# A two-layer perceiver block on one core: another front order, a rounded value and output fold, and query folds in column pairs

### What does this kernel compute?

```python
def layer0(x, ctx):                                   # x 8x64x512, ctx 8x256x128
    # 16 heads of 32, causal, the first 64 rows of ctx as context
    qp = x_normed @ Wq.T
    k, v = split(ctx @ Wkv_expand.T)
    x = x + softmax(mask(q @ k.T / sqrt(32))) @ v @ Wout.T
    # self attention with one head: only products of weights are used
    qkv -> Wqk = Wq_ @ Wk_.T,  Wvo = Wv_ @ o_proj
    ...                                               # then a ternary MLP
def layer1(x, ctx):
    # 16 heads; the query of head h in latent space
    W3[h] = Wq1[h].T @ (w_kc_q[h] @ W_qr[h])          # 512 x 64
    qr = x_normed @ W3[h];   qp = qr @ W_kr[h].T      # scores of qp with the rotated context
    ...                                               # then a state-space mixer and an expert MLP
```

### What was edited?

The inputs come in another order (keys' half of `kv0` first, `wq` in four pieces). TensorE does all four key products first and takes scores of group 0 right after the first query block. ScalarE and VectorE get other orders in the front. `Wvo` is made as three products of rounded parts: ScalarE rounds the high part in two copies of 128x2048 ahead of the exponential of the last group, GpSimd subtracts the low part. In layer 1 the fold of queries of groups 1 to 3 puts the small weight on TensorE's columns, two heads in two column halves, and transposes the result; the products `qp` of two heads are issued alternately. The diff, cut:

```diff
-            sp.dma_start(x3[:, 0, :], a["x"].rearrange("(t p) d -> t p d", p=P)[0]).then_inc(x_in[0], 16)
-            sp.dma_start(KVRAW[:, :], a["kv0"]).then_inc(kv0_in, 16)
-            for t in range(1, T):
+            sp.dma_start(KVRAW[:, 0:1024], a["kv0"][:, 0:1024]).then_inc(kv0_in, 16)
+            sp.dma_start(ident, a["consts"][:, 0:128]).then_inc(ident_in, 16)
+            for t in range(T):
                 sp.dma_start(x3[:, t, :], a["x"].rearrange("(t p) d -> t p d", p=P)[t]).then_inc(x_in[t], 16)
-            sp.dma_start(CONST[:, 0:465], a["consts"]).then_inc(consts_in, 16)
-            sp.dma_start(STG[:, 0:2048], a["wq"]).then_inc(wq_in, 16)
+            sp.dma_start(STG[:, 0:512], a["wq"][0]).then_inc(wq_in[0], 16)
+            sp.dma_start(KVRAW[:, 1024:1536], a["kv0"][:, 1024:1536]).then_inc(wv0_in, 16)
+            for m in range(1, KC):
+                sp.dma_start(STG[:, 512 * m:512 * (m + 1)], a["wq"][m]).then_inc(wq_in[m], 16)
+            sp.dma_start(CONST[:, 128:465], a["consts"][:, 128:465]).then_inc(consts_in, 16)
             sp.dma_start(CONST[:, 896:1152], a["ssm"]).then_inc(ssm_in, 16)
             sp.dma_start(STG[:, 4096:8192], a["fold_qk"]).then_inc(fold0_in[0], 16)
             sp.dma_start(STG[:, 2048:4096], a["wout"]).then_inc(wout_in, 16)
             sp.dma_start(KVROT[:, :], a["kv1"][:, 2048:4096]).then_inc(kv1_in, 16)
             sp.dma_start(ROPE[:, :], a["kv1"][:, 4096:4608]).then_inc(kv1_in, 16)
-            sp.wait_ge(wq_split_rest, 1)
-            sp.wait_ge(wq_split, 1)
+            sp.wait_ge(wq_split_rest, 2)
+            sp.wait_ge(wq_split, 2)
             sp.wait_ge(wout_split, 1)
             sp.dma_start(STG[:, 0:4096], a["fold_vo"]).then_inc(fold0_in[1], 16)
...
+            def tokens(t):
+                pe.wait_ge(normed, t + 1)
+                to_features("T0", t, lambda j: n0[:, t, P * j:P * (j + 1)])
+
             keys0(0)
             keys0(1)
+            keys0(2)
+            pe.wait_ge(ident_in, 16)
+            tokens(0)
+            keys0(3)
+            for t in range(1, T):
+                tokens(t)
+            pe.wait_ge(wv0_in, 16)
             context_values0(0)
-            pe.wait_ge(consts_in, 16)
-            for t in range(T):
-                pe.wait_ge(normed, t + 1)
-                to_features("T0", t, lambda j: n0[:, t, P * j:P * (j + 1)])
             context_values0(1)
-            context_values0(2)
-            context_values0(3)
-            pe.wait_ge(wq_split, 1)
-            pe.wait_ge(wq_split_rest, 1)
             for t in range(T):
                 pe.wait_ge(*emptied(("T0", t)))
...
-            fold_vo = lambda n: fold0("Wvo", n, STG[:, 0:4096], fold0_in[1])
+            def fold_vo(n):
+
+                if n == 0:
+                    pe.wait_ge(vo_high, 2)
+                    pe.wait_ge(vo_low, 1)
+                o = begin(("Wvo", n))
+                parts_ = (WQO[:, 0:4096], VOL[:, :])
+                for k in range(KC):
+                    last = three(o[:, :], [w[:, 512 * k + P * n:512 * k + P * (n + 1)] for w in parts_],
+                                 [w[:, 2048 + 512 * k:2048 + 512 * (k + 1)] for w in parts_], k == 0, k == KC - 1)
+                filled(("Wvo", n), last)
+
             queries0(0)
+            context_values0(2)
+            pe.wait_ge(consts_in, 16)
+            scores0(0)
             queries0(1)
-            scores0(0)
-            keys0(2)
+            context_values0(3)
+            scores0(1)
             queries0(2)
-            scores0(1)
-            keys0(3)
+            probs0_transposed(0)
             queries0(3)
-            probs0_transposed(0)
             scores0(2)
...
+            def features_by_pair(g, i):
+
+                if i == 0:
+                    pe.wait_ge(*emptied(("w12", g)))
+                o = begin(("wt", g, i))
+                for h in (2 * i, 2 * i + 1):
+                    r = R1 * (h % 2)
+                    last = pe.matmul(o[r:r + R1, :], w12[:, R1 * h:R1 * (h + 1)], wq1[:, h, :], start=True, stop=True)
+                filled(("wt", g, i), last)
+
+            def pair_transposed(g, i):
+                pe.wait_ge(*emptied(("wt", g, i)))
+                to_features("w3", (g, i), lambda j: wt[:, i, P * j:P * (j + 1)])
...
-            def queries_in_context(g, h):
-
-                pe.wait_ge(*emptied(("qr", g, h // 2)))
-                o = begin(("qp", g, h))
-                r = slice(R1 * (h % 2), R1 * (h % 2) + R1)
-                last = three(o[:, :], [kr[r, s, 2 * g + h // 2, :] for s in (0, 1)],
-                             [qr[r, s, h // 2, :] for s in (0, 1)], True, True)
-                filled(("qp", g, h), last)
+            def queries_in_context(g, i):
+
+                pe.wait_ge(*emptied(("qr", g, i)))
+                for h in (2 * i, 2 * i + 1):
+                    begin(("qp", g, h))
+                for n, (s, m) in enumerate(((0, 0), (0, 1), (1, 0))):
+                    for h in (2 * i, 2 * i + 1):
+                        r = slice(R1 * (h % 2), R1 * (h % 2) + R1)
+                        last = pe.matmul(psum(("qp", g, h))[:, :], kr[r, s, 2 * g + i, :], qr[r, m, i, :],
+                                         start=(n == 0), stop=(n == 2))
+                        if n == 2:
+                            filled(("qp", g, h), last)
...
+            key_blocks(0, (0,))
+            centred(0)
+            key_blocks(0, (1,))
+            centred(1)
+            centred(2)
+            high_tile("T0", 0, xt_high)
+            centred(3)
+            for t in range(1, T):
                 high_tile("T0", t, xt_high)
-            key_blocks(0)
-            key_blocks(1)
+            key_blocks(0, (2, 3))
             act.wait_ge(zeroed, 2)
             value_blocks(0)
...
             queries_out0(0)
+            key_blocks(1)
             value_blocks(1)
+            queries_out0(1)
             value_blocks(2)
-            queries_out0(1)
+            exp0(0)
             value_blocks(3)
+            queries_out0(2)
+            probs_out0(0)
+            key_blocks(2)
+            queries_out0(3)
+            exp0(1)
+            key_blocks(3)
             act.wait_ge(wout_in, 16)
             act.copy(WQO[:, 4096:6144], STG[:, 2048:4096]).then_inc(wout_high, 1)
-            exp0(0)
-            key_blocks(2)
-            queries_out0(2)
-            key_blocks(3)
-            queries_out0(3)
-            probs_out0(0)
-            exp0(1)
             out0(0)
...
             probs_out0(1)
             exp0(2)
             out0(1)
+            act.wait_ge(fold0_in[1], 16)
+            for i in (0, 1):
+                act.copy(WQO[:, 2048 * i:2048 * (i + 1)], stg4[:, i, :]).then_inc(vo_high, 1)
             probs_out0(2)
             exp0(3)
...
+            query_high(0)
+            query_low(0)
             for t in range(T):
                 low_tile("T0", t, xt_high, t + 1)
+            for m in range(1, KC):
+                query_high(m)
+            query_low(1)
...
             fold_low("Wqk", 0)
             softmax0_divide(2)
             softmax0_shift(3)
+            softmax0_divide(3)
             fold_low("Wqk", 1)
-            softmax0_divide(3)
             mixer_rates()
...
+            pool.wait_ge(vo_high, 2)
+            pool.wait_ge(*full(("O", G0 - 1, 1)))
+            for s in pieces(4096):
+                if s.start == 3072:
+                    pool.wait_ge(*full(("TO", T - 1)))
+                last = pool.tensor_tensor(VOL[:, s], STG[:, s], WQO[:, s].bitcast(F32), ALU.subtract)
+            last.then_inc(vo_low, 1)
```

More of the change, by code:

```diff
@@ L55, in psum_plan @@
 def psum_plan():
-    order = [("T0", 0), ("T0", 1), ("K", 0), ("K", 1), ("T0", 2), ("T0", 3)] + [("V", p) for p in range(4)]
     S = lambda g: [("S", g, 0), ("S", g, 1)]
@@ L60, in psum_plan @@
     O = lambda g: [("O", g, 0), ("O", g, 1)]
-    order += [("q", 0), ("q", 1)] + S(0) + [("K", 2), ("q", 2)] + S(1) + [("K", 3), ("q", 3)] + PT(0) + S(2) + O(0)
-    order += [("Wqk", 0)] + PT(1) + S(3) + O(1) + [("Wqk", 1)] + PT(2) + [("Wqk", 2)] + O(2) + PT(3) + [("Wqk", 3)] + O(3)
+    front = [(("K", g), g) for g in range(G0)] + [(("T0", t), 4 + t) for t in range(T)]
+    front += [(("V", 0), 4), (("V", 1), 5), (("q", 0), 6), (("V", 2), 7), (("S", 0, 0), 0), (("S", 0, 1), 4), (("q", 1), 1)]
+    front += [(("V", 3), 6), (("S", 1, 0), 5), (("S", 1, 1), 0), (("q", 2), 4), (("PT", 0, 0), 1), (("PT", 0, 1), 7), (("q", 3), 6)]
+    front += [(("S", 2, 0), 2), (("S", 2, 1), 5), (("O", 0, 0), 0), (("O", 0, 1), 4)]
+    order = []
+    order += [("Wqk", 0)] + PT(1) + S(3) + O(1) + [("PT", 2, 0), ("Wqk", 1), ("PT", 2, 1), ("Wqk", 2)] + O(2) + PT(3) + [("Wqk", 3)] + O(3)
     order += [("TO", t) for t in range(T)] + [("y0", t) for t in range(T)] + [("Wvo", 0), ("Wvo", 1)]
@@ L72, in psum_plan @@
     order += [("w12", 1), ("T3", T - 1), ("wo2", 0, 0), ("wo2", 0, 1), ("qr", 0, 0), ("qr", 0, 1)]
-    order += [("qp", 0, h) for h in range(HG)] + [("w3", 1, 0)]
```

(117 more changed lines are left out.)

### What does the profiler show before the change?

The page is one execution under the profiler, slowest core; times in us unless marked ns, Lnnn a source line. Parts: engine busy times, 40 slices in busy tenths (PEclk is TensorE's granted clock), DMA queues, the critical chain, the costliest instruction groups (busy, mean ns, idle before and its releaser), DMA issues.

```text
span 569.4 us, 7788 instructions
## 1 busy us (share of the span) xinstructions
PE 540.6 (95%) x2922; PEld 432.5 (76%) x2922; DVE 361.5 (63%) x732; ACT 273.2 (48%) x507; POOL 153.5 (27%) x178
## 2 busy tenths in 40 slices
PE   5999999999799999999999989989999999999997
PEld 2665666867688877789889868779987877777785
DVE  4588379968879995555475379878766343454400
ACT  4975303368757345553363464534245544563200
POOL 5140200220738014211111115300022433596000
PEclk9999899999999999999999999999999999999999
DMA  8440142170060130600420020301005341110001
GB/s 349 193 148 1 45 177 105 44 295 2 0 251 38 32 126 1 249 1 2 157 94 1 1 92 1 139 2 52 1 1 184 135 151 57 57 46 1 2 37 38
DMA packets 7381, 47.09 MB, mean 83 GB/s; under 512 B 816, under 2 KB 1072, under 8 KB 4272
## 3 DMA queue, kind: packets, MB, share of 16 engines
q1 hardware_dynamic: 7344, 46.59, 21.7%
HBM read 45.54 MB, written 1.05 MB: 82 GB/s over the span
## 4 chain that ended last, share of the span: by engine, by line
PE 60%; DVE 27%; ACT 7%; issue 4%; DMA 1%; SPq 0%; POOL 0%; DVEq 0%; ACTq 0%
PE bank L470 12%; PE bank L472 10%; PE bank L471 10%; PE bank L559 3%; PE bank L684 2%; DVE STG L1900 2%; PE bank L809 2%; PE bank L1022 2%; PE bank L1021 2%; PE bank L1020 2%; PE bank L772 2%; PE bank L733 2%; DVE CONST L1583 2%; DMA STG<-in_wq 1%; PE bank L481 1%
## 5 line engine op out<-in xcount | busy, mean ns | idle before, releaser
L2023 POOL TENSOR_SCALAR PW<-PW,CONST 128x256 f32<-128x256 f32 x64 | 30.0, 482 | 119.5 <-DVE CONST L1800 109.5
L1962 POOL TENSOR_TENSOR RING<-STG,RING 128x512 fp32r<-128x512 f32 (+1 forms) x27 | 31.7, 1200 | 78.2 <-DVE NX L1477 39.8
L1900 DVE TENSOR_TENSOR STG<-STG,bank 128x512 f32<-128x512 f32 x33 | 22.5, 682 | 33.1 <-ACT STG L1387 33.0
L1424 DVE TENSOR_TENSOR PTW<-bank,PTW 128x512 fp32r<-128x512 f32 x32 | 22.1, 690 | 32.8 <-ACT PTW L1091 32.8
L470 PE MATMUL bank<-XT,RING 128*128 128x512 f32 (+1 forms) x104 | 38.3, 368 | 2.3 <-DVE STG L1900 1.4
L1319 ACT ACTIVATE PW<-bank,CONST 128x256 f32<-128x256 f32 x32 | 15.2, 475 | 51.4 <-DVE CONST L1787 51.4
L1991 POOL TENSOR_SCALAR STG<-STG,CONST 128x512 f32<-128x512 f32 x24 | 19.6, 839 | 75.1 <-DVE CONST L1591 75.1
L471 PE MATMUL bank<-XT,RING 128*128 128x512 f32 (+1 forms) x104 | 37.2, 357 | 0.0
L472 PE MATMUL bank<-XT,RING 128*128 128x512 f32 (+1 forms) x104 | 37.1, 357 | 0.0
L684 PE MATMUL bank<-FCT,XT 128*128 128x512 f32 x128 | 31.5, 397 | 0.7 <-ACT HB L1225 0.5
L712 PE MATMUL bank<-PJT,HT 128*128 128x512 f32 x128 | 30.4, 394 | 0.3 <-issue 0.3
(11 more groups left out here) (311 smaller groups left out, 1601.3 us busy)
## 6 DMA issues: line engine op xcount, KB each, us to landing
STG<-in_queries SPq DMA_DIRECT2D x4, 2176.0 KB, 8.4
STG<-in_mlp SPq DMA_DIRECT2D x11, 704.0 KB, 4.2
STG<-in_values SPq DMA_DIRECT2D x4, 1280.0 KB, 6.3
STG<-in_fc SPq DMA_DIRECT2D x4, 1024.0 KB, 5.9
STG<-in_pj SPq DMA_DIRECT2D x4, 1024.0 KB, 4.9
STG<-in_fold_qk SPq DMA_DIRECT2D x1, 2048.0 KB, 12.1
STG<-in_fold_vo SPq DMA_DIRECT2D x1, 2048.0 KB, 7.4
WDF<-in_wd SPq DMA_DIRECT2D x2, 1024.0 KB, 7.6
```

Of the source, the lines that this page charges most:

```text
L1424: dve.tensor_tensor(dst, psum(x)[:, :] if src is None else src, high.bitcast(F32), ALU.subtract).then_inc(*freed(x))
L1900: dve.tensor_tensor(hh[k % 2], sg[k % 2], bank[bank_of[x] + 1][:, :], ALU.mult).then_inc(*freed(x))
L1962: last = pool.tensor_tensor(dst[:, s], raw[:, s], high[:, s].bitcast(F32), ALU.subtract)
L2023: last = pool.tensor_scalar(pw[:, b % 4, i, :], pw[:, b % 4, i, :], mxs[:, u + 4 + i:u + 5 + i], 1.0, ALU.mult, ALU.mult)
```

### How fast was the old version?

| what | value |
| --- | --- |
| median of 3 runs | 569.3 us (568.92 to 570.93) |
| the profiled execution, time / span | 571.33 us / 569.4 us |
| TensorE (PE) busy | 540.6 us, 95% |
| VectorE (DVE) / ScalarE (ACT) / GpSimd (POOL) busy | 63% / 48% / 27% |
| granted TensorE clock | 0.997 of full speed |
| chain that ended last, by engine | PE 60%, DVE 27%, ACT 7%, issue 4% |
| transfer of `fold_vo`, 2 MB, issue to landing | 7.4 us |
| four transposes of 128x128 in the attention of layer 1 | 0.60 us from first start to last end, the next product 0.35 us after their start |

### Did it help?

Slower: a run takes 0.51% more time than it did.

The kernel after took 572.8 us (median of 4, 571.39 to 573.78) against 569.23 before: ratio 1.0051, interval 1.0031 to 1.0071 (the quotient of the two medians is 1.0063, inside that interval). It is slower by 3.6 us, where 5.8 us less were forecast.

A forecast was written before the change was run, and what follows sets the result against it. The prediction took TensorE (95% busy) to bound the kernel nearly everywhere. Front -0.5, value and output fold -2.5, layer 1 -2.4 and tail -0.4 summed to -5.8 us, giving 563.5 us, range 557.5 to 567.5.

The forecast's parts named there:

- The start comes 4 us earlier: Front: first query block at about 12.7 us instead of 16.70, 4 us earlier; softmax starts about 5 us earlier.
- Most of it is lost again, the front nets -0.5 us (-4 to +2): Front: fold_vo arrives near 50 us, last exponential near 55 instead of 53.15; net -0.5 us (-4 to +2).
- The rounded Wvo gives -2.5 us: Value and output fold: 48 rounded products take 11.2 us where 16 plain ones take 13.75, -2.5 us.
- Column halves give -2.4 us: Layer 1, query folds: about -1 us for each of three groups, less small waits, -2.4 us.
- Alternating the heads of qp gives nothing: Layer 1, products qp: two heads already start side by side, so issuing them alternately gains nothing.
- The tail gives -0.4 us: Tail of the kernel: a gain of 0.4 us.
- The strongest way to slower: Front and layer 1: fold_vo at 53, low part delays Wvo, column halves run serially; about 573 us; chance of slower 0.05.

### Why was the prediction wrong?

The forecast was 563.5 us; 572.8 was measured, slower than before.

**The main cause.** ScalarE works through its list in order, and the change put the two rounding copies of fold_vo (the 2 MB of weights from which Wvo is made), with the wait for its arrival, ahead of the last probability copies and the last softmax exponential, while it pushed back the copy of wout on which the request of fold_vo depends. fold_vo arrived at 53.7 us, ScalarE had idled 7.57 us for it, the last exponential began at 58.42 us instead of 53.15, and TensorE, which needed the probability copies, stood still for 6.69 us before 58.10. With nothing but the wout copy moved forward, so that fold_vo was requested at 34.58 instead of 44.98 us, the kernel took 564.2 us: 8.6 us less. With the two copies and their wait alone moved behind the exponential it took 565.4. Two independent edits of the same wait remove the loss, and a third kernel without the rounded fold took 564.6.

The Trainium skill (Perfetto Trace Analysis, Tensor Engine Instruction (MATMUL, LD_WEIGHTS)) calls ScalarE, VectorE and GpSimd strict first-in, first-out engines. This trace agrees: the exponential's input was made by 50.62 us and it ran at 58.42, behind the copies.

**Point by point.**

- *The start comes 4 us earlier.* In kind right, in size too large: the first query block began 2.5 us earlier (14.17 for 16.70), the first scores 4.4 us. At the last exponential 2.5 us of that are left even without any wait for fold_vo (50.62 in the kernel that makes Wvo by plain products, for 53.15 before).
- *Most of it is lost again, the front nets -0.5 us (-4 to +2).* This is the step that failed. The mechanism was named: late wout copy, GpSimd's low part, the transfer, two copies ahead of the exponential. The size was not: the forecast had fold_vo arriving near 50 and the exponential near 55. It left out the 1.91 us of the wout copy itself (the copy began at 36.95, as forecast) and took 7.4 us for a transfer that needed 8.73; the arrival was at 53.74 and the exponential at 58.42. It also counted nothing for the clock. TensorE, out of work from 51.4 to 58.1 us, came back at half speed: from the value products at 58.10 to the last group's transposes at 64.87 it needed 6.77 us, and the same work 4.36 us (51.06 to 55.42) with the wout copy moved forward, 2.4 us less. By the traces y0 began 4.1 us later than before; the traced execution of before had itself lost about 1.7 us at a granted clock of 0.58 (an estimate from 4 us at that clock), which most of its executions do not, so against those it is about 5.8 us later. The one part of this step that came as forecast is VectorE's fold behind the last division: from the last exponential to its division it is 2.64 us (58.42 to 61.06) for 3.70 (53.15 to 56.85), 1.1 us back.
- *The rounded Wvo gives -2.5 us.* This missed too. The fold did get shorter (half of it 5.44 us for 6.87), but TensorE gave nearly all of it back, most of it in two waits of about 1.1 us each for VectorE's normalisation of the last token tile: from y0's first product to the product behind Wvo it took 26.75 us before and 26.67 after. VectorE's reductions, which come next in the chain, began 0.7 us earlier relative to y0 (31.30 us after it instead of 31.99). Once the wait for fold_vo was gone, plain and rounded Wvo differed by 0.4 us (564.6 and 564.2).
- *Column halves give -2.4 us.* Only about -0.4: after stood 3.5 us behind before where the folds of layer 1 begin and 3.1 us behind them. The halves did run side by side, and read from start to start the engine's own time shrank: in group 2 the two stretches took 3.41 us before (the 1.9 us each in the forecast are lengths of rows, which overlap what follows), and now the four products 1.86 (1.72 were forecast) and the eight transposes 0.84 (0.7). Groups 2 and 3 gained 0.5 us each, but group 1 lost 0.6: its shorter products ended sooner, and TensorE then waited 1.18 us (for 0.20 before) for VectorE's low parts of `qp`. With the old folds alone put back the kernel took 573.7 us, 0.9 more, and that wait was 0.31 us.
- *Alternating the heads of qp gives nothing.* Right: 0.90 us for a pair both times.
- *The tail gives -0.4 us.* It gave more, 1.2 us (from 3.1 us behind to 1.9). TensorE's waits past 125 us for VectorE's low parts of the context (`CC`), value (`WO`) and query (`QP`) operands (total in us, times, longest), before and then after:

```profile
PE bank L470 <- DVE CC L1424: 2.4, 3, 1.6
...
PE bank L470 <- DVE WO L1424: 1.6, 2, 1.0
...
PE bank L470 <- DVE QP L1424: 1.2, 2, 1.0
```

```profile
PE bank L483 <- DVE QP L1497: 2.2, 2, 1.2
...
PE bank L483 <- DVE CC L1497: 1.2, 2, 0.8
PE bank L483 <- DVE WO L1497: 1.0, 2, 0.6
```

The waits for context and value low parts on VectorE are 1.8 us shorter (behind 360 us, where after catches up, 3.1 us before and 1.2 after), which agrees with its new order; that for `qp` is 1.0 us longer, in group 1. The order was not run by itself, so its share is argued and not shown.

- *The strongest way to slower: fold_vo arrives at 53, GpSimd's low part then holds up Wvo, and column halves run one after the other, about 573 us.* Its time and the arrival (53.7 us) were met, its two costs were not: GpSimd's low part was done at 79.6 us and the first product of Wvo, at 82.96, did not wait for it, and the column halves ran side by side. That 573 is close to the measured 572.8 is luck.

Term by term, about +5.8 us for the front (with the estimated 1.7), -0.7 behind y0, -0.4 and -1.2 in layer 1 make +3.5, the difference of the medians, where -0.5, -2.5, -2.4 and -0.4 were forecast.

### What carries over to other kernels?

A load's wait placed in the list of an engine that also serves the critical chain makes everything behind it wait: trace the load back to its request, with every copy and subtraction on which the request depends and their own lengths, and place it by its arrival. Moving one copy to where the chain doesn't feel it can delay the transfer that hangs on it by 10 us. A product that gets cheaper gains only up to the next wait (here twice: half of Wvo 1.4 us shorter, then 1.1 us of wait; the first stretch of a group's fold 0.9 us shorter, then 1.18 us of wait for 0.20), so compare first with what the other engines need in the same stretch.

### What did the runs show of the hardware?

- A gap in TensorE's work cost more than its length. After 6.7 us without work the granted clock was 0.51 from 56 to 63 us, and the work in there took 2.4 us longer. In the traced execution of before, 1.9 us without work and eight transposes were followed by a clock of 0.58 from 59 to 63 us; seven other executions of that kernel had a mean clock of 0.999 or more. In the kernel with plain Wvo the clock stayed at 9 tenths or more in every slice. The Trainium skill (TensorE: Matmul & The Clock Gate, Terms) prices time at a reduced clock as that time by the missing share of clock pulses; for 4.9 us at half rate (58.1 to 63) an estimate by it is 2.4 us, and the trace agrees.
- Products in different row halves of TensorE overtook the order of the program. Before, the three products of one head (rows 0 to 63) were written ahead of the three of the next head (rows 64 to 127), yet the trace has the heads' products side by side; after the first two, at 284.15 us, TensorE's timeline of the kernel before goes on:

```profile
284.48 0.40 PE L471 MATMUL bank<-QR,KR 64*128 64x512 f32 x2
284.72 0.40 PE L472 MATMUL bank<-QR,KR 64*128 64x512 f32 x2
```

The Trainium skill (TensorE: Matmul & The Clock Gate, Step-by-step: what each phase is for) says that matrix products stay in program order and only weight loads are pulled ahead. Here the measurement differs: the second head's first product starts with the first head's first, ahead of two that stand before it in the program. Writing them alternately took the same 0.90 us.
